# Slot marks of three expert pairs moved from VectorE to GpSimd, with the gathers regrouped around the stores

**Trace summary.** How to read it: one execution, slowest core, us unless ns; L and a number is a source line. 1 busy time by engine, 2 the same in 40 slices (tenths; PEclk the granted TensorE clock), 3 DMA queues, 4 the chain that set the end, 5 groups by cost and what they waited for, 6 DMA issues and landing times.

```text
span 565.6 us, 12071 instructions
## 1 busy us (share of the span) xinstructions
PE 417.9 (74%) x4013; PEld 325.8 (58%) x4013; DVE 400.4 (71%) x1582; ACT 292.1 (52%) x560; POOL 301.8 (53%) x213
## 2 busy tenths in 40 slices
PE   5898888999898888999832434414999899994900
PEld 5787788966787778986421221102477676764700
DVE  3878769799678869789966558898756688716200
ACT  2778860047589972016765650006387777664400
POOL 0477760017768871006700001787777888888773
PEclk8989999999899999999955555556699999997965
DMA  8769904689877903669999980111132344443332
GB/s 169 145 165 262 219 15 104 155 188 260 241 166 147 161 25 72 148 194 278 268 313 340 307 306 9 42 47 48 51 89 89 35 74 76 75 74 36 30 32 19
DMA packets 86116, 77.44 MB, mean 137 GB/s; under 512 B 15022, under 2 KB 82930, under 8 KB 85810
## 3 DMA queue, kind: packets, MB, share of 16 engines
q1 hardware_dynamic: 68674, 64.52, 44.1%
q0 software_dynamic: 10368, 8.40, 10.3%
q10 hardware_dynamic: 7024, 3.89, 3.0%
HBM read 52.27 MB, written 39.39 MB: 162 GB/s over the span
## 4 chain that ended last, share of the span: by engine, by line
PE 30%; POOL 22%; DVE 17%; issue 11%; DMA 11%; ACT 6%; SPq 1%; ACTq 1%; DVEq 0%; POOLq 0%
POOL out L1903 12%; PE banks L1015 9%; POOL hid L1889 7%; PE banks L1042 5%; PE banks L941 4%; PE banks L1052 3%; DMA xin<-in_x 3%; PE banks L1085 3%; ACT xn L692 2%; DMA out<-hid,index 2%; PE banks L927 2%; DVE xn L1563 2%; DMA const<-constants 1%; DMA xin<-zeros 1%; POOL small L1879 1%
## 5 line engine op out<-in xcount | busy, mean ns | idle before, releaser
L1263 DVE BATCH_NORM_STATS2 stats<-hid 120x6 f32<-120x128 f32 (+1 forms) x512 | 105.0, 278 | 18.0 <-ACT hid L683 17.6
L1889 POOL DMA_INDIRECT hid<-kept,index x64 | 67.7, 1058 | 88.5 <-DVE index L1668 69.6
L1903 POOL DMA_INDIRECT out<-hid,index x56 | 89.4, 1597 | 21.0 <-issue 15.9
L941 PE MATMUL banks<-const,xt 128*120 128x128 f32 x512 | 73.6, 289 | 11.0 <-ACT xt L678 10.6
L787 ACT ACTIVATE xt<-banks 128x480 f32<-128x480 f32 x64 | 36.3, 571 | 84.6 <-PE banks L1042 83.4
L941 PEld LDWEIGHTS banks<-const,xt 128*120 128x120 f32 x512 | 63.7, 191 | 19.5 <-ACT xt L678 13.4
L1811 POOL TENSOR_TENSOR small<-small,powers 120x16 f32<-120x16 f32 (+2 forms) x18 | 47.9, 2662 | 45.5 <-DVE small L1281 45.5
L1879 POOL TENSOR_TENSOR small<-small,powers 120x16 f32<-120x16 f32 x15 | 43.2, 2900 | 41.5 <-DVE small L1281 36.1
L1015 PE MATMUL banks<-xn,ring 122*120 122x128 f32 x512 | 58.7, 276 | 6.3 <-DMA xn<-s 3.1
L1172 PE MATMUL banks<-xt,w_ring 128*128 128x512 f32 x128 | 62.2, 622 | 0.0
L1015 PEld LDWEIGHTS banks<-xn,ring 122*120 122x120 f32 x512 | 57.5, 189 | 7.4 <-issue 7.2
(11 more groups left out here) (222 smaller groups left out, 700.3 us busy)
## 6 DMA issues: line engine op xcount, KB each, us to landing
kept<-out SPq DMA_DIRECT2D x1, 15008.0 KB, 50.1
xin<-in_x SPq DMA_DIRECT2D x28, 480.0 KB, 6.9
out<-hid SPq DMA_DIRECT2D x14, 960.0 KB, 11.0
w_ring<-in_L_ffn_W SPq DMA_DIRECT2D x16, 256.0 KB, 3.2
ring<-toeplitz SPq DMA_DIRECT2D x32, 112.5 KB
toeplitz<-ring SPq DMA_DIRECT2D x6, 545.0 KB, 10.9
out<-hid SPq DMA_DIRECT2D x2, 784.0 KB
xin<-in_x SPq DMA_DIRECT2D x4, 384.0 KB
```

The source lines that it names most:

```text
L941: mm = pe.matmul(banks[0:L, 2 + n % 4, i * D:(i + 1) * D], xt[:, n % 2, i, :], cut["basis_t"], start=True, stop=True)
L1263: ins = dve.bn_stats(stats[:, slot, b, :], hid[:, bass.ds(c * HB + b, 1), :].rearrange("p a k -> p (a k)"))
L1889: pool.indirect_dma_start(found[:, n, :], None, kept, bass.IndirectOffsetOnAxis(ap=index[:, n:n + 1], axis=0)).then_inc(found_in[e], 16)
L1903: pool.indirect_dma_start(rows, at_rows, adds[:, n, :], None, compute_op=ALU.add).then_inc(added, 16)
```

**Timings so far.**

| | before |
|---|---|
| median time | 567.26 us |
| the profiled execution: time, span | 567.47 us, 565.6 us |
| PE busy | 417.9 us (74%) |
| DVE busy | 400.4 us (71%) |
| ACT busy | 292.1 us (52%) |
| POOL busy | 301.8 us (53%) |
| chain that ended last, by engine | PE 30%, POOL 22%, DVE 17%, issue 11%, DMA 11%, ACT 6% |

**Reference program.**

```python
h = dct_frames(x)                                     # 32 rows x 938 frames x 128
h = h + recurrence(layernorm(h), nu, theta, gamma_real, gamma_imag)
# experts, on xf = layernorm(h) as 30016 rows of 128
probs = softmax(xf @ Wr, axis=0)
vals, idx = top_k(probs.T, 1024)                      # 8 experts, 1024 rows each
sel = xf[idx]
hh = gelu(einsum('ecd,edf->ecf', sel, W1) + b1[:, None, :])
out_e = einsum('ecf,efd->ecd', hh, W2) + b2[:, None, :]
output = zeros_like(xf).at[idx.reshape(-1)].add((vals[..., None] * out_e).reshape(-1, 128))
return h + output
```

**Change tried.** VectorE keeps the marks of the first pair (experts 0 and 1). Those of the other three pairs are issued by GpSimd, as the same two-part `tensor_scalar` of 128x1024 half-precision elements per part, between gathers: both experts of a pair ahead of gather 8, 16 and 28. A new semaphore tells GpSimd that a pair's bounds are written. The marks of expert e wait there for TensorE's reads of the table two experts back, as they did on VectorE. In front of the first stores stand 44 gathers in place of 54, and four in place of two follow each expert's adds.

```diff
-FOUND_FIRST = 54
+FOUND_FIRST = 44
+MARKED_AHEAD_OF = (8, 16, 28)
-FOUND_BETWEEN = 2
+FOUND_BETWEEN = 4
@@ VectorE
             def mark(e):
 
-                if e > 1:
-                    dve.wait_ge(row_ready, 2 * e - 2)
                 for part in range(2):
                     ins = dve.tensor_scalar(onehot[:, e % 2, part, :], half["slots"],
                                             bounds[:, 1, 2 * e + part:2 * e + part + 1], None, ALU.is_ge)
@@ extract
                 dve.tensor_tensor(bounds[:, 1, cols], shared[:, pair, :], below_in_front, ALU.add
-                                  ).then_inc(dve_own, own.one())
-                dve.wait_ge(dve_own, own.all())
+                                  ).then_inc(bounds_ready, 1)
+                dve.wait_ge(dve_own, own.all())
+                dve.wait_ge(bounds_ready, pair + 1)
@@
-                for e in (2 * pair, 2 * pair + 1):
-                    mark(e)
+                if pair == 0:
+                    mark(0)
+                    mark(1)
@@ GpSimd
+            def mark(e):
+
+                pool.wait_ge(row_ready, 2 * e - 2)
+                pool.wait_ge(bounds_ready, e // 2 + 1)
+                for part in range(2):
+                    ins = pool.tensor_scalar(onehot[:, e % 2, part, :], half["slots"],
+                                             bounds[:, 1, 2 * e + part:2 * e + part + 1], None, ALU.is_ge)
+                ins.then_inc(onehot_ready, 1)
+
             pool.wait_ge(kept_in, 16)
             for n in range(FOUND_FIRST):
+                if n in MARKED_AHEAD_OF:
+                    pair = 1 + MARKED_AHEAD_OF.index(n)
+                    mark(2 * pair)
+                    mark(2 * pair + 1)
                 find(n)
             n = FOUND_FIRST
             for e in range(E):
```

More of the change, by code:

```diff
@@ L444, in build @@
         rank_ready = sem("rank_ready")
+        bounds_ready = sem("bounds_ready")
         base_ready = sem("base_ready")
```

**Effect.** New time over old: 1.0649, so slower.

| | before | after |
|---|---|---|
| median of ten runs | 568.16 us | 604.94 us |
| ratio, 95% interval | | 1.0649, 1.0608 to 1.069 |
| span of the profiled execution | 565.6 us | 602.6 us |
| GpSimd busy | 301.8 us | 333.7 us |
| GpSimd from its first gather to the start of its last add | 350.12 to 556.24: 206.1 us | 349.39 to 592.32: 242.9 us |

A forecast was written before the change was run, and what follows sets the result against it. The prediction took GpSimd's queue from its first gather to its last add to set the end. It summed 567.3 + 13 (marks) + 3 (wait for bounds) + 1 (later products) to about 584 us, range 576 to 592.

The forecast's parts named there:

- What bounds the kernel: GpSimd from first gather to last add: its queue's length sets the end; VectorE, TensorE and ScalarE have slack.
- The price of a mark: Twelve marks in GpSimd's queue: about 1.05 us each, scaled from its copy, adding about 13 us with turn-rounds.
- The wait for the third pair's bounds: GpSimd at about 377 us waits some 5 us for VectorE's bounds, about 2 already lost in slow gathers: 3 us more.
- The later products: Experts' products delayed by later marks: should mostly fit behind GpSimd's queue, adding 1 us.
- The regrouping: GpSimd's gathers: same number, ten moved from ahead of the first stores to between the adds; shortens nothing.
- the other price that the prediction weighed: Rival: GpSimd half-precision mark some 0.6 us and bounds wait closes, 8 us added, 575 us; within 2%: chance 0.22.

**Why the prediction had the right path and missed the time.**

**The main cause.** The change put twelve marks (`tensor_scalar` instructions) of 2.85 us, 34.0 us together, into GpSimd's list of gathers and adds, which had only some 5 us of waits in it and whose end is the end of the kernel. With twelve such marks added on GpSimd that nobody waited for, and nothing else in the program changed, the kernel took 600.76 us against 567.83, which is most of the change from 568.16 to 604.94. What is left is mainly the 5.9 us that GpSimd waited ahead of its marks, less the time that its gathers took less.

**What bounds the kernel: right.** The prediction took GpSimd's list, from the first gather on, as what sets the end. From the first gather to the last add it grew by 36.8 us (206.1 to 242.9), the span by 37.0.

**The price of a mark: wrong, and this is the step that failed.** The prediction scaled the mark from GpSimd's plain copy of 960 two-byte elements (0.98 us) to about 1.05 us, so 13 us for twelve. Measured was 2.85 us each, 34.0 us for all: 21 us more, and 584 + 21 is the 605 measured. Scaling the copy by its size was sound: with single instructions issued on GpSimd behind the last add, a copy of 1024 took 1.04 us. What failed was taking arithmetic for a copy: in that run a compare or a subtraction of 1024 elements took 2.84 or 2.85 us and a compare of 512 took 1.56, so some 2.5 ns an element by an estimate from the two sizes, where the copy takes about 1. On VectorE the mark takes 0.48 us. The trace before held a hint that was passed over, beside VectorE's own marks:

```profile
L1821 POOL TENSOR_TENSOR between<-hid,small 120x640 f32<-120x640 f32 x16 | 20.1, 1257 | 2.7 <-POOL small L1811 2.4
L1608 DVE TENSOR_SCALAR ring<-setup,bounds 128x1024 f16<-128x1024 f16 x16 | 6.7, 481 | 0.0
```

GpSimd's `tensor_tensor` of 640 elements, 1.26 us, costs about 2 ns an element, and at that rate the twelve would have been about 24 us.

The Trainium skill, GPSIMD Engine Reference, section Engine selection, advises VectorE for elementwise work and says that GpSimd handles one-input operations at roughly line rate. The trace agrees for the copy (1.04 us for 1024 elements, about 1 ns each) and not for `tensor_scalar` (2.84 us for the same one input, with all other engines idle); here the measurement decides.

**The wait for the third pair's bounds: right, its size partly by luck.** The prediction had about 5 us of waiting until VectorE has written the third pair's bounds, less 2 us that slow gathers had cost before, so 3. Measured were 5.9 us of waiting, and the gathers took 1.8 us less in all, so 4. The times behind this size were both wrong and made up for each other: GpSimd arrived at 382.7 us where 377 was forecast, and the bounds came at 388.1 where 382 was forecast, as the longer marks delayed both.

**The later products: covered, as forecast, though far later.** The prediction gave 1 us to the experts' products that come later. They came about 26 us late, far later than it thought, and still the first store found its result: it was there at 443.4 us (442.24 + 1.14), and the store went out at 448.04.

```profile
442.24 1.14 DVE L1744 SCALAR_TENSOR_TENSOR hid<-hid,setup 128x128 f32<-128x128 f32 x4
448.04 1.25 POOL L1908 DMA_INDIRECT out<-hid,index  x1 [0.30 <-issue]
```

The later experts' results too were there at least 5 us ahead of their adds. (The chain that ended last, on the page of the changed kernel, gives GpSimd only 16% and runs through these products in places; with such margins that does not mean that the end waited for them.) With about as much lateness alone (23 us), made on VectorE and with GpSimd's list left as it was, the kernel took 585.5 us against 568.39. So the lateness has a price of its own, 17 us, but it is paid in time in which GpSimd stands idle, and in the changed kernel the marks took that time up. The dearer marks themselves both made the products so late and covered the lateness, so it is in part luck that this term came out near its forecast.

**The regrouping: nothing, in this kernel.** The prediction gave no effect to the gathers' new places between the adds. With the old grouping put back into the changed kernel it took 604.2 us. In the kernel before the regrouping alone did cost 0.7% (571.43 us against 567.83), with a wait of 6.4 us for the first result that was not there before.

**The range.** Its upper end, 592 us, left no room for a mark of twice the assumed price, although no row showed GpSimd doing this operation, and the other price that the prediction weighed, 0.6 us, lay below the assumed one.

The sum, from GpSimd's groups: marks +34.0, waits ahead of them +5.9, gathers -1.8 with -0.5 in the idle time ahead of them, adds -0.6 with -0.4, stores +0.2, together +36.8 us.

**What to carry to other kernels.**

Before work is moved to an engine, ask whether that engine's own list sets the end: here VectorE was freed of about 5 us that nobody waited for, and GpSimd was given 34 that the end of the kernel waited for. A price on GpSimd is best taken from a row of the same kind of instruction, as the copy's price did not hold for arithmetic here (1.04 us against 2.84); where no such row exists, the range should have room for two or three times the nearest one. Two delays that end at the same engine need not add: here the marks alone cost 33 us and lateness alone 17, and the change with both cost 37. The longer list hides the later data, and each has to be tried with the other held back to see what it costs.

**What the hardware showed that was not expected.**

A one-input `tensor_scalar` on GpSimd takes 2.84 us for 128x1024 elements, in half as in full precision (2.84 and 2.85 us), against 1.04 us for a copy of the same size and 0.48 us for the same instruction on VectorE: a step from copy to arithmetic by a factor of 2.7. It took as long beside the other engines' work (2.85 us) as alone. VectorE, on the other hand, was slower beside it: a `tensor_scalar` of 122x512 half-precision elements that took 0.41 to 0.56 us in the kernel before took up to 1.65 us while GpSimd ran marks that nobody read.
